# Own instruction orders for the first eight and the last seven steps of a pipelined four-layer kernel

## The chip, the cores and the metric

The kernel runs on one core of a Trainium2 chip. The metric is the device time of one launch in microseconds; lower is better. Before the change it was 1315.16 us, the median of three runs (1312.47 to 1316.79).

## What is computed

128 sequences of 64 tokens, 128 features each, pass through four residual blocks:

```python
x = x + _L0_xattn_ref(_layernorm(x), ctx, ctx, ...)        # a: one head of 128, softmax over 64 keys
x = x + _L0_ffn_ref(_layernorm(x), ...)                    # b, z: 8 heads, values and outputs mixed
                                                           #       by the best 2 of 5 gates
x = x + _L1_xattn_ref(_layernorm(x), ctx, ctx, mask, ...)  # c: 16 heads of 8
x = x + _L1_ffn_ref(_layernorm(x), ...)                    # d: quantised 128 -> 512, 3-tap convolution,
                                                           #       silu, quantised 512 -> 128
return x
```

## The kernel before

A tile is two sequences, 128 tokens on the 128 partitions; there are 64 tiles. The work of a tile is cut into *parts*, each a small function on one engine, whose names tell the block: `a_...`, `b_...` (with `z_...` for the gated output of b), `c_...`, `d_...`. PE is TensorE, DVE VectorE, ACT ScalarE, POOL GpSimd, SP the queue that issues the DMAs.

The tiles are software-pipelined by hand. A *program* is a list of pairs (lag, part) for one engine; in step n each part works on tile n - lag. Block a has lag 0, the front of b lag 1, its values lag 2, z and the front of c lag 3, the back of c and the quantiser and first matmuls of d lag 4, the rest of d lag 5. A tile thus takes six steps from loading to storing. Steps -1 to 7 are written out, steps 8 to 61 are a hardware loop that holds two steps, and steps 62 to 68 are written out again. In the written-out steps before, `step` goes through the same list as the loop does and leaves out the parts whose tile does not exist. Each engine runs its own list in order; a part waits on the semaphores that its `need` lines name, and everything queued behind it on that engine waits too.

What bounds the order is mostly that buffers are single. The eight PSUM banks are given to blocks: `bA` to a; `b0`, `b1`, `b2` to b and z; `c0`, `c1` to c; `d0`, `d1` to d. So the next tile's `b_turn` can only follow the copy-out `b_os`, the next `c_turn` only follows `c_end`, and `d_hidden` of a tile follows `d_end` of the one before.

Once only, and in pieces between the steps, the weights of blocks c and d are prepared: `first` (small casts), `late_sums` (sums of weights, after the DMAs of `late_weights`), `late_scales` (quantised weights), `late_taps` (the three convolution taps), `late_copies` and `late_rest` (turned weights). They are DVE and PE work in steps -1 to 4.

The parts that matter below: `b_vgates` (DVE) writes the gates `b_wv`; `b_vprod` (POOL) multiplies them out to `b_VP`; `b_vsum` (DVE, three adds) sums to `b_V`; `b_values` (PE) uses it; `b_os` (ACT) copies out `b_O`; `z_prod` (POOL) makes `z_P`; `z_sum` (DVE, three adds) sums it to `z_Z`. In d, `d_norm` to `d_unscale` (DVE) quantise, `d_turn` (PE) and `d_xt` (ACT) turn, `d_hidden` (PE) has seven matmul pieces, `d_tanh` (ACT), `d_silu`, `d_gabsmax`, `d_grsc`, `d_grcp`, `d_gscale` (DVE) quantise again, `d_turng` (PE), `d_gt` (ACT), `d_down` (PE), `d_end` (DVE) writes `y`.

Of the kernel before, what the change touches and what calls it, by code (L numbers as in the profile page):

```python
# [66 lines left out]
def moe_transformer(nc, x, ctx1024, mask, w, consts, out):  # L67
# [5 lines left out]
    with ExitStack() as ctx:  # L73
# [186 lines left out]
        def _(sp):  # L260
            def first(t, i):
                if once(t):
                    return
# [5 lines left out]
            def late(t, i):  # L269
                if once(t):  # L270
                    return
# [3 lines left out]
            def load(t, i):  # L275
                need(sp, "a_xb", t - 1)
                need(sp, "x_bn", t - 1)
                need(sp, "a_T", t - 1)
# [3 lines left out]
            def load1(t, i):  # L282
                need(sp, "c_ng", t - 1)
# [3 lines left out]
            def store(t, i):  # L287
                need(sp, "d_out", t + 1)
                sp.dma_start(out_rows[bass.ds(t * TOK, TOK), :], y[i][:, :]).then_inc(y_out[i], 16)

            run(sp, [
                (-1, load), (-1, first), (2, load1), (0, late), (5, store)])
# [4 lines left out]
        def _(pool):  # L297
# [10 lines left out]
            def first(t, i):  # L308
                if once(t):
                    return  # L310
                pool.wait_ge(w_a, 16 * len(a_weights))

            def late(t, i):
                if once(t):
                    return
# [38 lines left out]
            def c_bias_add(t, i):  # L354
                sig(nc.gpsimd.tensor_tensor(c_xb[:, :], x2[i][:, :], c_bias[:, :], ALU.add), "c_xb")

            rstd_x3 = rstd("x3")
            run(pool, [
                (-1, first), (5, rstd_x3), (4, c_bias_add), (2, b_vprod), (0, a_bias), (1, ln_pow), (1, late),
                (2, z_prod)])  # L360

        @block.scalar
        def _(act):
# [8 lines left out]
            def c_masks(t, i):  # L372
                sig(nc.scalar.activation(c_ng[:, :], mrow[i][:, :], ACT.Copy, bias=-MASK_BIG, scale=MASK_BIG), "c_ng")
# [44 lines left out]
            def c_vs(t, i):  # L418
                for b in range(2):
# [67 lines left out]
            def norm_of(k, tiles, o, done_, free):  # L487
# [11 lines left out]
            c_exps0, c_exps1, c_pt0, c_pt1 = c_exps(0, c0), c_exps(1, c1), c_pt(0, c0), c_pt(1, c1)  # L499
            run(act, [  # L500
# [3 lines left out]
                (3, c_masks), (3, c_qs), (3, c_vs), (0, a_exp)])  # L504

        @block.tensor
        def _(pe):
# [78 lines left out]
            def b_queries(t, i):  # L586
                for j in range(J0):
# [3 lines left out]
            def b_keys(t, i):  # L591
                for j in range(J0):
# [26 lines left out]
            def b_scores(t, i):  # L619
                need(pe, "b_K", t + 1)  # L620
# [15 lines left out]
            def c_scores(t, i):  # L636
# [463 lines left out]
```

## Time and profile before

| what | value |
|---|---|
| median of three runs | 1315.16 us |
| profiled execution, its own time | 1313.4 us |
| span of that execution's trace | 1311.5 us |
| PE busy, share of the span | 1183.2 us, 90% |
| DVE busy | 1125.4 us, 86% |
| ACT busy | 1001.2 us, 76% |
| POOL busy | 730.7 us, 56% |

The span runs from the first to the last instruction of the trace; the execution's own time is 1.9 us longer. The busy shares are means over three stages, the written-out beginning, the loop and the written-out end, which the trace must be asked for one by one. Times inside the trace count from the start of the span.

### The profile page before, as it was taken

The numbers are of one execution on the slowest core, as the hardware profiler recorded it, in microseconds if no ns is written. First come the engines' busy times: TensorE is split into PE (matmuls) and PEld (weight loads), VectorE is DVE, ScalarE is ACT, GpSimd is POOL, SyncE is SP. The second block draws the span as 40 slices with busy tenths as digits, with TensorE's granted clock in tenths as the row PEclk, the third lists the DMA queues.
The fourth block names the chain that finished last, engine by engine and source line by source line (L and its number), as shares of the span: only waits on it lengthen the run. The fifth ranks groups of instructions, "written<-read, shape, count | busy, mean of one in ns | idle before, by whom it ended". The sixth has DMA issues, their size and how long they took to land.

```text
span 1311.5 us, 36778 instructions
## 1 busy us (share of the span) xinstructions
PE 1183.2 (90%) x12884; PEld 870.6 (66%) x12884; DVE 1125.4 (86%) x3503; ACT 1001.2 (76%) x3586; POOL 730.7 (56%) x404
## 2 busy tenths in 40 slices
PE   3689999999999999999999999999999999999875
PEld 2566766766776676677667667766766776676642
DVE  4678998899899889989988998998898899898852
ACT  2478888788888878878887887888788787877742
POOL 1556556655655665565566556556655655655520
PEclk9799999999999999999999999999999999999976
DMA  3000000000000000000000000000000000000000
GB/s 86 11 10 17 12 17 16 8 16 16 12 12 16 16 8 16 16 11 14 16 16 8 16 16 12 13 16 16 8 16 16 10 14 16 16 8 14 10 3 6
DMA packets 45099, 19.72 MB, mean 15 GB/s; under 512 B 9541, under 2 KB 44679, under 8 KB 45066
## 3 DMA queue, kind: packets, MB, share of 16 engines
q1 hardware_dynamic: 44202, 19.03, 5.2%
q8 instruction: 19, 0.31, 0.1%
q10 hardware_dynamic: 864, 0.26, 0.1%
q14 instruction: 14, 0.11, 0.0%
HBM read 15.08 MB, written 4.19 MB: 15 GB/s over the span
## 4 chain that ended last, share of the span: by engine, by line
PE 51%; ACT 33%; DVE 8%; issue 4%; POOL 2%; SPq 1%; DMA 0%; DVEq 0%; POOLq 0%
PE bank L553 40%; ACT c_E L457 15%; PE bank L556 11%; ACT b_E L441 8%; ACT d_XP L370 3%; ACT b_PT L370 2%; POOL ln_r L330 2%; ACT b_O L370 2%; ACT b_xn L493 1%; DVE ln_mv L855 1%; ACT c_OT L370 1%; SPq L273 1%; DVE b_cmp L890 1%; DVE d_s L981 0%; DVE b_cmp L891 0%
## 5 line engine op out<-in xcount | busy, mean ns | idle before, releaser
L352 POOL TENSOR_TENSOR z_P<-b_O,b_cf 128x2560 f32<-128x2560 f32 x64 | 290.7, 4542 | 26.6 <-DVE b_cf L947 26.6
L344 POOL TENSOR_TENSOR b_VP<-b_wv,b_GX 128x2560 f32<-128x2560 f32 x64 | 286.6, 4479 | 23.5 <-DVE b_wv L907 23.5
L336 POOL TENSOR_TENSOR a_xb<-xin,a_bv 128x128 f32<-128x128 f32 x64 | 29.0, 453 | 402.2 <-DVE x L882 402.2
L457 ACT ACTIVATE c_E<-bank,c_max 128x64 f32<-128x64 f32 x1024 | 232.4, 412 | 1.1 <-DVE c_max L918 1.1
L553 PE MATMUL bank<-W1K,d_XP 128*128 128x512 f32 x384 | 189.1, 630 | 0.0
L370 ACT ACTIVATE b_O<-bank 128x260 f32<-128x260 f32 x128 | 42.6, 385 | 139.9 <-PE bank L553 139.9
L553 PEld LDWEIGHTS bank<-W1K,d_XP 128*128 128x128 f32 x384 | 70.0, 196 | 79.7 <-issue 79.7
L441 ACT ACTIVATE b_E<-bank,b_max 128x64 f32<-128x64 f32 x512 | 116.0, 410 | 3.4 <-DVE b_max L913 3.4
L330 POOL TENSOR_TENSOR ln_r<-ln_v,halfneg 128x3 f32<-128x3 f32 x68 | 58.6, 862 | 87.7 <-DVE ln_v L862 84.5
L925 DVE TENSOR_TENSOR z<-z_P 128x1280 f32<-128x1280 f32 x64 | 102.2, 1597 | 0.0
L918 DVE TENSOR_REDUCE c_max<-bank 128x8 f32<-128x512 f32 x128 | 87.7, 685 | 12.2 <-PE bank L553 12.2
L370 ACT ACTIVATE c_PT<-bank 128x512 f32<-128x512 f32 x128 | 90.2, 706 | 7.9 <-PE bank L556 7.9
L890 DVE TENSOR_TENSOR b_cmp<-bank,b_GX 128x64 f32<-128x64 f32 (+3 forms) x256 | 56.0, 223 | 36.5 <-ACT b_GX L370 36.5
L934 DVE TENSOR_TENSOR b_V<-b_VP 128x1024 f32<-128x1024 f32 x64 | 78.0, 1218 | 2.0 <-POOL b_VP L344 2.0
L556 PE MATMUL bank<-ident,c_E 128*128 128x128 f32 x512 | 77.8, 275 | 0.0
L370 ACT ACTIVATE d_XP<-bank 128x126 f32<-128x126 f32 (+1 forms) x192 | 39.2, 277 | 50.0 <-PE bank L556 50.0
L553 PE MATMUL bank<-b_K,b_Q 64*64 64x64 f32 x2048 | 73.5, 221 | 2.0 <-ACT b_K L370 2.0
L553 PE MATMUL bank<-b_V,b_PT 64*64 64x65 f32 x2048 | 74.6, 222 | 0.2 <-DVE b_V L938 0.2
L553 PE MATMUL bank<-c_V,c_PT 128*64 128x18 f32 x2048 | 71.3, 212 | 0.7 <-ACT c_PT L370 0.7
L556 PE MATMUL bank<-ident,z_Z 128*128 128x128 f32 x192 | 34.7, 291 | 40.7 <-ACT b_PT L370 38.7
L553 PE MATMUL bank<-c_KM,c_Q 32*64 32x256 f32 x1024 | 70.8, 391 | 0.0
L553 PEld LDWEIGHTS bank<-b_K,b_Q 64*64 64x64 f32 x2048 | 64.8, 134 | 9.0 <-issue 2.7
(172 smaller groups left out, 3368.1 us busy)
## 6 DMA issues: line engine op xcount, KB each, us to landing
cin<-ctx_dram SPq DMA_DIRECT2D x128, 64.0 KB, 1.9
xin<-x_dram SPq DMA_DIRECT2D x64, 64.0 KB, 1.8
out_dram<-y SPq DMA_DIRECT2D x64, 64.0 KB, 1.6
mrow<-mask_dram SPq DMA_DIRECT2D x64, 4.1 KB
m_wk<-m_wk_dram SPq DMA_DIRECT2D x1, 256.0 KB, 3.3
m_wq<-m_wq_dram SPq DMA_DIRECT2D x1, 256.0 KB, 3.6
w1raw<-w_dram SPq DMA_DIRECT2D x1, 256.0 KB
w2raw<-w_dram SPq DMA_DIRECT2D x1, 256.0 KB
```

The costliest lines, as they stand in the source:

```text
L330: sig(nc.gpsimd.tensor_tensor(ln_r[i][:, :], ln_v[:, :], halfneg[:, 0:1].broadcast_to([P, len(LN)]), ALU.pow), "ln_rstd")
L344: sig(nc.gpsimd.tensor_tensor(b_VP[:, :, :, :], g, v, ALU.mult), "b_VP")
L352: sig(nc.gpsimd.tensor_tensor(z_P[:, :, :, :], a, c, ALU.mult), "z_ZP")
L370: return sig(nc.scalar.activation(o, i_, ACT.Copy), name)
L441: last = nc.scalar.activation(b_E[:, g * SEQ:(g + 1) * SEQ], b0[:, g * SEQ:(g + 1) * SEQ], ACT.Exp, bias=b_max[:, g:g + 1])
L457: last = nc.scalar.activation(c_E[:, h, g % J4, g // J4, :], bk[:, g * SEQ:(g + 1) * SEQ], ACT.Exp, bias=c_max[:, h, g:g + 1])
L553: return nc.tensor.matmul(o, l, r, start=start, stop=stop)
L556: return nc.tensor.transpose(o, a, ident[:, :])
L890: v.tensor_tensor(b_cmp[:, :, 0:E - d, d - 1], raw[:, :, d:E], g[:, :, 0:E - d], ALU.is_gt)
L918: sig(v.tensor_reduce(c_max[:, b, :], bk[:, :].rearrange("p (j k) -> p j k", j=J1), AX, ALU.max, negate=True), f"c_max{b}")
L925: sig(v.tensor_tensor(z_1[:, :, :, :], z_P[:, :, 0:4, :], z_P[:, :, 4:8, :], ALU.add), "z_1")
L934: sig(v.tensor_tensor(b_V1[:, :, :, :], b_VP[:, :, 0:2, :], b_VP[:, :, 2:4, :], ALU.add), "b_V1")
```

## The change

The written-out steps no longer follow the loop's list. Each engine gets two new lists of pairs (tile, part): `fill`, which stands for steps -1 to 7, and `drain`, which stands for steps 62 to 68 and counts tiles from the end (-1 is tile 63). Every part is issued once per tile as before, so the instructions are the same and only their places differ; the lags of tiles against each other stay nearly the same too. The loop's lists keep their order; the once-only parts leave them.

Since the order around a part now differs, its waits do too. `edge` is a wait that is issued in the written-out steps only. In the loop some waits go (`z_ZP`, `a_O`, `a_recip`, `c_xb` on DVE; `b_V`, `b_OS0`, `a_x1`, `x_in`, `d_GTs` on PE; `x_bn`, `a_T` on SP) and some are added (`b_XT`, `z_ZT`, `b_Q` on PE; `c_in`, `c_S0`, `c_O` on ACT; `c_x3` on POOL; `d_out` on DVE).

```diff
+        def edge(eng, name, count):
+
+            if isinstance(count, int):
+                need(eng, name, count)
+
...
-        def step(program, n, par):
-
-            for lag, part in program:
-                t = n - lag
-                whole = part.__name__.startswith("ln_")
-                if not isinstance(n, int) or (LN_FROM <= t < LN_TO if whole else 0 <= t < TILES):
-                    part(t, (par + lag) % 2)
-
-        def once(t):
-
-            return not isinstance(t, int) or t > 0
+        def fill(eng, parts):
+
+            for t, part in parts:
+                part(t, t % 2)
 
         def run(eng, program):
 
             assert all(LAG_MIN <= lag <= LAG_MAX for lag, _ in program)
-            for n in range(LAG_MIN, LOOP_FROM):
-                step(program, n, n % 2)
             with eng.Fori(LOOP_FROM // 2, LOOP_TO // 2) as i:
                 for par in range(2):
-                    step(program, 2 * i + par, par)
-            for n in range(LOOP_TO, TILES + LAG_MAX):
-                step(program, n, n % 2)
+                    for lag, part in program:
+                        part(2 * i + par - lag, (par + lag) % 2)
+
+        def drain(eng, parts):
+
+            for k, part in parts:
+                part(TILES + k, k % 2)
...
             def c_masks(t, i):
+                act.wait_ge(c_in[i], tile_dmas(t, i))
+                need(act, "c_S0", t)
...
             def c_vs(t, i):
+                edge(act, "c_qkv", t + 1)
+                need(act, "c_O", t)
...
+                (1, b_masks), (0, z_sum), (1, b_vgates), (2, a_max), (1, b_maxes), (0, late_copies), (1, b_vsum),
...
+                (-2, a_xt), (-5, c_norm), (-3, b_norm), (-1, a_norm), (-5, c_xt), (-3, b_xt), (-5, c_masks),
+                (-2, a_qkvs), (-5, c_vs), (-3, b_gxs), (-5, c_qs), (-7, d_gt), (-3, b_tanh), (-2, a_exp), (-3, b_ks),
...
+                (-1, c_normalise), (-2, d_gscale), (-1, c_end), (-1, bn_x3), (-1, aggr_x3), (-1, vareps_x3),
```

The three added pieces at the end are from DVE's `fill`, ACT's `drain` and DVE's `drain`.

Three places show what moves. The first is DVE at the start of the program, after the small casts: `a_small` are block a's row maximum and its reciprocal for tile 0, `x_0` is the end of block a for it, `c_bvw`, `wstat` and `jmask` are `late_sums`, `c_bias` and the next `wstat` begin `late_scales`, and `w1q` and `w2q` are quantised weights. Before, `late_sums` (not shown) and all of `late_scales` stand ahead of the reciprocal:

```order
L781 TENSOR_TENSOR c_bias<-bank,c_bo 128x128
L783 TENSOR_SCALAR wstat<-bank 128x2
L784 RECIPROCAL wstat<-wstat 128x2
L786 TENSOR_SCALAR w1q<-w1raw,wstat 128x512
L787 TENSOR_SCALAR w1q<-w1q 128x512
L788 TENSOR_SCALAR w1q<-w1q,wstat 128x512
L789 TENSOR_SCALAR w2q<-w2raw,wstat 128x512
L790 TENSOR_SCALAR w2q<-w2q 128x512
L791 TENSOR_SCALAR w2q<-w2q 128x512
L876 RECIPROCAL a_small<-a_small 128x1
L830 BN_STATS st_x<-xin 128x6
L882 SCALAR_TENSOR_TENSOR x_0<-bank,a_small,a_xb 128x128
```

DVE behind the small casts with the change:

```order
L951 TENSOR_REDUCE a_small<-bank 128x1
L955 RECIPROCAL a_small<-a_small 128x1
L962 SCALAR_TENSOR_TENSOR x_0<-bank,a_small,a_xb 128x128
L909 BN_STATS st_x<-x_0 128x6
L857 TENSOR_SCALAR c_bvw<-ones,c_bv 128x128
L858 TENSOR_REDUCE wstat<-w1raw 128x1
L860 TENSOR_REDUCE wstat<-w2raw 128x1
L861 TENSOR_TENSOR jmask<-jmask 128x4
L934 BN_AGGR ln_mv<-st_x 128x2
```

Block a of tile 0 now ends ahead of the weights' work, and the statistics of its result stand right behind; `late_scales` comes after them.

The second place is PE in the first step of the end, from the last matmuls of block c's back (`c_OT`) on: `b_xn` and `m_wg` are `b_turn` and `b_gatevals` of tile 61, `c_xn`, `cin` and `c_XT` are `c_turn` and `c_proj` of tile 59, `a_XT` is `a_proj` of tile 62, and `d_g` is `d_turng`. Before:

```order
L553 MATMUL bank<-c_wo,c_OT 64x128 x4
L556 MATMUL bank<-ident,b_xn 128x128
L553 MATMUL bank<-a_XT,a_wq 128x128
L553 MATMUL bank<-a_XT,a_wk 128x128
L553 MATMUL bank<-a_wv,a_XT 128x128
L556 MATMUL bank<-ident,c_xn 128x128
L556 MATMUL bank<-ident,cin_1 128x128
L553 MATMUL bank<-m_wg,b_XT 128x400
L556 MATMUL bank<-ident,d_g 128x128 x4
```

The same stretch of PE with the change:

```order
L599 MATMUL bank<-c_wo,c_OT 64x128 x4
L599 MATMUL bank<-a_XT,a_wq 128x128
L599 MATMUL bank<-a_XT,a_wk 128x128
L599 MATMUL bank<-a_wv,a_XT 128x128
L602 MATMUL bank<-ident,c_xn 128x128
L602 MATMUL bank<-ident,cin_1 128x128
L602 MATMUL bank<-ident,b_xn 128x128
L599 MATMUL bank<-c_XT,c_wq 128x128
L599 MATMUL bank<-c_XT,c_wk 128x128
L599 MATMUL bank<-c_wv,c_XT 128x128
L599 MATMUL bank<-m_wg,b_XT 128x400
```

Tile 59's front of c has moved ahead of tile 61's front of b; ACT's list above moves the same way, and `d_turng` follows much later.

The third place is the very end of PE, the last tile's back of c and the last two tiles' d. Before:

```order
L556 MATMUL bank<-ident,c_ON 128x128
L553 MATMUL bank<-c_wo,c_OT 64x128 x4
L556 MATMUL bank<-ident,d_g 128x128 x4
L556 MATMUL bank<-ident,d_q 128x128
L553 MATMUL bank<-W2T,d_GT 128x128 x4
L553 MATMUL bank<-CB,onesb 128x512
L553 MATMUL bank<-W1K,d_XP 128x512 x3
```

The same stretch of PE with the change:

```order
L602 MATMUL bank<-ident,c_ON 128x128
L599 MATMUL bank<-c_wo,c_OT 64x128 x4
L602 MATMUL bank<-ident,d_g 128x128 x4
L599 MATMUL bank<-W2T,d_GT 128x128 x4
L602 MATMUL bank<-ident,d_q 128x128
L599 MATMUL bank<-CB,onesb 128x512
L599 MATMUL bank<-W1K,d_XP 128x512 x3
```

On PE only `d_down` of tile 62 (`W2T`) has moved ahead of tile 63's `d_turn` (`d_q`); what lets `d_turng` start is on DVE, whose list above has tile 62's `d_gscale` ahead of tile 63's `c_end`.

## Rows read from the trace of the kernel before

**Rows 1.** The page: granted PE clock by fortieths; the last chain's shares by engine

```profile
PEclk9799999999999999999999999999999999999976
...
PE 51%; ACT 33%; DVE 8%; issue 4%; POOL 2%; SPq 1%; DMA 0%; DVEq 0%; POOLq 0%
```

**Rows 2.** Windows: stretch, length, busy time of each engine, PE clock, DMA

```profile
8.86:148.00 139.14, 108.37 (x1122) 83.00 (x1122) 104.12 (x330) 86.04 (x304) 71.32 (x37) 0.94 0.07 20
148.00:1181.90 1033.90, 973.19 (x10860) 720.36 (x10856) 933.21 (x2917) 841.08 (x3025) 611.90 (x325) 1.00 0.05 14
1181.90:1309.50 127.60, 101.65 (x915) 67.20 (x910) 86.52 (x250) 72.06 (x257) 43.84 (x26) 0.84 0.03 8
```

**Rows 3.** Timeline, DVE: start, length; `d_end` of steps 7, 61, 65 and 67

```profile
147.66 0.35 DVE L1032 SCALAR_TENSOR_TENSOR y<-bank,d_s,x 128x128 f32<-128x128 f32 x1
...
1181.56 0.35 DVE L1032 SCALAR_TENSOR_TENSOR y<-bank,d_s,x 128x128 f32<-128x128 f32 x1
...
1258.99 0.35 DVE L1032 SCALAR_TENSOR_TENSOR y<-bank,d_s,x 128x128 f32<-128x128 f32 x1
...
1297.26 0.35 DVE L1032 SCALAR_TENSOR_TENSOR y<-bank,d_s,x 128x128 f32<-128x128 f32 x1 [0.87 <-PE bank L553]
```

**Rows 4.** Timeline of the start: in brackets, idle time before and what ended it

```profile
16.43 0.29 DVE L770 TENSOR_SCALAR c_bvw<-ones,c_bv 128x128 f32<-128x128 f32 x1 [5.56 <-DMA m_wo<-m_wo_dram]
...
22.98 0.35 DVE L882 SCALAR_TENSOR_TENSOR x<-bank,a_small,a_xb 128x128 f32<-128x128 f32 x1
...
25.22 0.16 DVE L867 SCALAR_TENSOR_TENSOR ln_n<-ln_mv,ln_r 128x3 f32<-128x3 f32 x1 [0.97 <-POOL ln_r L330]
...
32.19 4.48 POOL L344 TENSOR_TENSOR b_VP<-b_wv,b_GX 128x2560 f32<-128x2560 f32 x1 [7.00 <-DVE b_wv L907]
```

**Rows 5.** Timeline of step 3, and all of `z_sum`'s first adds (min/median/max ns)

```profile
47.69 4.48 POOL L344 TENSOR_TENSOR b_VP<-b_wv,b_GX 128x2560 f32<-128x2560 f32 x1 [0.37 <-DVE b_wv L907]
...
50.38 3.13 DVE L925 TENSOR_TENSOR z<-z_P 128x1280 f32<-128x1280 f32 x1
...
54.82 1.22 DVE L934 TENSOR_TENSOR b_V<-b_VP 128x1024 f32<-128x1024 f32 x1
...
L925 DVE TENSOR_TENSOR z<-z_P x64: 1482/1558/3135, 50.4 to 1259.9; 128x1280 f32<-128x1280 f32 x64
```

**Rows 6.** Chain in order of time, step 3 into 4: start, length, work

```profile
62.05 0.50 ACT b_xn L493
```

**Rows 7.** A group of the page (busy, mean ns, idle before); SP's register moves

```profile
L370 ACT ACTIVATE d_XP<-bank 128x126 f32<-128x126 f32 (+1 forms) x192 | 39.2, 277 | 50.0 <-PE bank L556 50.0
...
L289 SPq MOVE out_dram<-y x54: 29/29/29, 167.2 to 1182.0; - x54
```

**Rows 8.** Timeline of step 62: block b's front on ACT

```profile
1192.27 0.49 ACT L493 ACTIVATE b_xn<-x,ln_n,ln_r 128x128 f32<-128x128 f32 x1
...
1194.78 0.52 ACT L370 ACTIVATE b_GX<-bank 128x400 f32<-128x400 f32 x1
```

**Rows 9.** Timeline and chain: `d_hidden` in steps 64 and 65; the clock, by windows

```profile
1239.84 2.84 PE L553 MATMUL bank<-W1K,d_XP 128*128 128x512 f32 x6
...
1259.49 5.83 PE bank L553 x7
...
1239.00:1251.00 12.00, 9.52 (x124) 6.70 (x119) 10.13 (x23) 8.66 (x33) 4.05 (x3) 1.00 0.05 13
1251.00:1264.00 13.00, 10.63 (x41) 5.68 (x42) 8.16 (x19) 5.96 (x25) 4.36 (x3) 0.51 0.02 6
```

**Rows 10.** Timeline of step 67: the second-last tile's d, the last tile's d

```profile
1290.89 0.29 DVE L976 TENSOR_TENSOR x<-bank,c_xb 128x128 f32<-128x128 f32 x1 [0.60 <-PE bank L553]
...
1292.41 1.12 PE L556 MATMUL bank<-ident,d_g 128*128 128x128 f32 x4 [1.56 <-DVE d_g L1023]
...
1293.57 0.69 ACT L471 ACTIVATE d_GT<-bank,neground 128x512 bf16<-128x512 f32 x1 [3.98 <-PE bank L556]
...
1294.36 0.41 DVE L1006 TENSOR_SCALAR bank<-x,st_x 128x128 f32<-128x128 f32 x1 [1.73 <-ACT d_GT L471]
```

More of the change, by code:

```diff
@@ L733, in _ @@
             c_turnp0, c_turnp1 = c_turnp(0, c0), c_turnp(1, c1)
-            run(pe, [
-                (4, c_turnp0), (3, z_turn), (4, late_end), (4, c_turnp1), (1, a_mix), (3, z_down), (3, late_rest),
-                (4, c_values), (2, b_values), (4, c_turno), (0, a_turn), (0, first), (2, late_taps), (4, c_down),
-                (1, b_turn), (0, a_proj), (3, c_turn), (1, b_gatevals), (5, d_turng), (0, a_scores),
-                (0, late_sums), (3, c_proj), (1, b_queries), (1, b_keys), (3, c_scores), (4, d_turn), (5, d_down),
-                (1, b_scores), (0, a_turnp), (4, d_hidden), (1, b_turnp)])
+            fill(pe, [
+                (0, first), (0, a_turn), (0, a_proj), (0, a_scores), (0, a_turnp), (0, a_mix), (1, a_turn),
+                (0, late_sums), (1, a_proj), (0, b_turn), (0, b_gatevals), (0, b_keys), (0, b_queries), (1, a_scores),
+                (0, b_scores), (0, b_turnp), (1, a_turnp), (0, late_taps), (1, a_mix), (0, b_values), (2, a_turn),
+                (2, a_proj), (1, b_turn), (1, b_gatevals), (2, a_scores), (1, b_queries), (1, b_keys), (1, b_scores),
+                (2, a_turnp), (1, b_turnp), (2, a_mix), (0, z_turn), (0, late_rest), (0, z_down), (1, b_values),
+                (3, a_turn), (3, a_proj), (2, b_turn), (0, c_turn), (2, b_gatevals), (3, a_scores), (0, c_proj),
+                (2, b_queries), (2, b_keys), (0, c_scores), (2, b_scores), (2, b_turnp), (3, a_turnp), (0, c_turnp0),
+                (1, z_turn), (0, c_turnp1), (3, a_mix), (1, z_down), (0, c_values), (2, b_values), (4, a_turn),
+                (0, c_turno), (4, a_proj), (3, b_turn), (0, c_down), (3, b_gatevals), (1, c_turn), (4, a_scores),
+                (3, b_queries), (0, late_end), (1, c_proj), (3, b_keys), (4, a_turnp), (1, c_scores), (0, d_turn),
+                (3, b_scores), (0, d_hidden), (3, b_turnp), (1, c_turnp0), (2, z_turn), (1, c_turnp1), (4, a_mix),
+                (2, z_down), (1, c_values), (3, b_values), (1, c_turno), (5, a_turn), (1, c_down), (4, b_turn),
+                (5, a_proj), (2, c_turn), (4, b_gatevals), (2, c_proj), (0, d_turng), (5, a_scores), (4, b_queries),
+                (4, b_keys), (2, c_scores), (0, d_down), (1, d_turn), (4, b_scores), (1, d_hidden), (5, a_turnp),
+                (4, b_turnp), (2, c_turnp0), (3, z_turn), (2, c_turnp1), (5, a_mix), (3, z_down), (2, c_values),
+                (4, b_values), (2, c_turno), (6, a_turn), (2, c_down), (5, b_turn), (6, a_proj), (3, c_turn),
+                (5, b_gatevals), (1, d_turng), (6, a_scores), (3, c_proj), (5, b_queries), (5, b_keys), (3, c_scores),
+                (2, d_turn), (1, d_down), (5, b_scores), (6, a_turnp), (2, d_hidden), (5, b_turnp), (3, c_turnp0),
+                (4, z_turn), (3, c_turnp1), (6, a_mix), (4, z_down), (3, c_values), (5, b_values), (3, c_turno),
+                (7, a_turn), (3, c_down), (6, b_turn), (7, a_proj), (4, c_turn), (6, b_gatevals), (2, d_turng),
+                (7, a_scores), (4, c_proj), (6, b_queries), (6, b_keys), (4, c_scores), (3, d_turn), (2, d_down),
+                (6, b_scores), (7, a_turnp), (3, d_hidden), (6, b_turnp)])
@@ L1044, in _ @@
             run(dve, [
                 (2, b_maxes), (4, c_max1), (3, z_sum), (2, b_vsum), (3, z_end), (-1, bn_x), (1, a_end), (3, bn_x2),
-                (4, c_recips), (1, bn_x1), (3, aggr_x2), (-1, aggr_x), (1, aggr_x1), (4, c_normalise),
-                (1, ln_vareps), (5, d_silu), (2, b_recips), (1, ln_negmean), (2, b_coef), (3, late_rest),
-                (0, late_sums), (5, d_gabsmax), (-1, first), (5, d_grsc), (4, c_end), (4, bn_x3), (5, d_grcp),
-                (5, d_gscale), (4, aggr_x3), (1, late_taps), (2, late_copies), (4, vareps_x3), (1, b_compare),
@@ L1050, in _ @@
-                (0, a_max), (0, late_scales), (1, b_ranks), (3, c_spread), (1, b_masks), (4, d_norm),
-                (1, b_vgates), (4, d_absmax), (4, d_rsc), (4, d_rcp), (4, d_scale), (4, d_unscale), (3, c_max0),
-                (0, a_recip), (5, d_gcoef), (5, d_end)])
+                (4, c_recips), (1, bn_x1), (3, aggr_x2), (-1, aggr_x), (1, aggr_x1), (4, c_normalise), (1, ln_vareps),
+                (5, d_silu), (2, b_recips), (1, ln_negmean), (2, b_coef), (5, d_gabsmax), (5, d_grsc), (4, c_end),
```

218 lines of the change are left out of this document (173 added, 45 removed).

## The prediction

> **What bounds the kernel now.** I read the page first: its chain that ended last lies 51% on PE and 33% on ACT, and the PE clock falls only in the second fortieth and at the end [rows 1]. Then the windows of the three stages [rows 2]. In the loop PE works 973.19 of 1033.90 us, 94%, at the full clock; between the `d_end` of step 7 and that of step 61 lie 54 steps in 1033.9 us, 19.15 us each [rows 3]. A step gives one tile, so the ten tiles' worth of work outside the loop would take 191 us at that pace. It takes 277.6 us: 148.0 up to the `d_end` of step 7 and 129.6 behind that of step 61. Of the 86 us between, 8.9 are the start before the first matmul [rows 2]; most of the rest is one tile's latency at either end, which no order removes, since a tile still passes through six steps. So the orders can win only what engines wait for each other inside the early and the late steps. I followed those waits in the timeline, in the order of the program, and set the new lists against it, part by part, with the traced durations.
>
> **The start, steps 0 to 2.** DVE waits 5.56 us for the last weights' DMA and then does `late_sums` at 16.43, while block a's scores of tile 0 are ready; `a_end` comes only at 22.98, behind `late_scales`, and the normalisation of its result at 25.22 [rows 4]. In the new list `a_end` comes first. But PE now also waits for `w_b` ahead of tile 0's first matmul, which I put at 0.7 us, and `late_sums` (its DMAs stand where they stood in SP's queue) and `late_scales` still precede `ln_negmean` on DVE. So of the 6 us by which `a_end` is early, most go back: `ln_negmean` comes at about 23.9, 1.3 us early. The gates follow `late_taps` on DVE as before, with one row maximum less ahead of them, and tile 0's `b_vprod` starts at 30.75 instead of 32.19 [rows 4]. Term: -1.4 us; between -2.5 (the maximum of what `ln_negmean` could win) and -0.5.
>
> **Steps 2 and 3.** Here the row shows a collision. POOL's `b_vprod` of tile 1 runs from 47.69 to 52.17; the first add of `z_sum` starts at 50.38 and takes 3.13 us where it takes 1.48 at the least, and ends 1.34 us after POOL does; `b_vsum` can begin only at 54.82 [rows 5]. In the new list `z_sum` of tile 0 stands ahead of `b_vgates`, which releases `b_vprod`: POOL is idle during the adds, `b_vprod` starts later, by my count at 48.95, and `b_vsum` begins at 53.5 with nothing between. The page "SBUF — State Buffer" of the Trainium skill, in its section "SBUF: two separate sides", says that a GpSimd operation and a DVE operation with two SBUF inputs hold the shared port pair one at a time, each for the whole instruction; the 3.13 us agree with it. By that rule the adds are best moved away from `b_vprod`, and without it the same move would only hold `b_vprod` up by 1.3 us. From the rows alone the turn is worth 1.3 us at `b_vsum`, on top of which PE no longer does `late_rest` and `late_taps` in front of `b_values` and `b_turn`. Against that stands that `late_rest` now lies between `z_turn` and `z_down`, in front of the statistics of the next layer. At tile 2's `b_norm`, 62.05 before [rows 6], I count 2.0 us won if PE is at the lower clock there and 2.95 at the higher; I take 2.5, so the term of these two steps is another -1.1.
>
> **Steps 4 to 7.** In step 4 three late-weight operations stand on DVE in front of `c_end`, and ACT does tile 3's and tile 5's normalisations before `c_ot`; one such normalisation is 0.49 us [rows 8]. That puts the front of c back by between nothing and 1.2 us; I take +0.65. Steps 5 to 7 have the loop's order but for `c_proj`, and can at best fall from what they take to the loop's 19.15; I give them -0.35. The beginning together: -2.2 us, between -4.0 and -0.8.
>
> **The loop.** Same parts, same order. PE and DVE lose waits, ACT gains two or three a step. ACT waits for PE ahead of `d_xt` anyway, 50.0 us in 64 steps or 0.78 us each [rows 7], and the new waits stand ahead of that with their semaphores long since set. The nearest row for an instruction that computes nothing is SP's register move, 29 ns [rows 7]: 54 steps of it are 1.6 us. I take nothing, between -1.6 and +1.6.
>
> **The end, steps 62 to 64.** This is where the new order looks worse. The front of c of tile 59 goes ahead of the front of b of tile 61 on PE, and on ACT the normalisation of tile 63 and the copies of a and c go ahead of `b_gxs`. DVE does `d_silu` and `d_gabsmax` before the reciprocals too. Counted through, `b_norm` moves from 1192.27 to 1193.3 and `b_gxs` from 1194.78 to 1196.1 [rows 8]; `b_vprod`, the quantiser of d and the exponentials follow, and the step ends 1.4 us late. The next two have the same kind of order but less to do, and the delay neither goes nor grows much. Term: +1.4, between nothing and 4.2, which is 1.4 in each of three steps.
>
> **Steps 65 and 66.** From here on there is no block a, then no b, and the chain through c and d decides: `d_end` to `d_end` from 1258.99 to 1297.26 is 38.3 us for two steps [rows 3], as long as full steps. In the new list `d_gscale` comes before `c_end`, `d_turng` before `c_turn` in step 65, and `rstd_x3` before `z_prod` on POOL. So PE has no gap between `c_turn` and `c_proj`, and `d_norm` comes earlier. At the lower clock I count that step 65 ends 0.5 us ahead of the old one, at the higher 1.3; with the 1.4 made up, the term is -1.9 to -2.7, and I take -2.3. Step 66 depends on the clock: seven pieces of `d_hidden` take 5.83 us where six take 2.84 at the full clock, and PE stood at 0.51 of it from 1251 on, that is at 1.2 of its 2.4 GHz, after stretches in which it waited for c and d [rows 9]. If the clock stays down, step 66 wins 0.3 us, if it stays up one step longer 2.8. Since the gaps ahead of it in step 65 shrink but do not vanish, I take the middle, -1.5. The page "TensorE: Matmul & The Clock Gate", section "What's actually happening", says that the throttled state is the default and activity releases it; by that rule an order with fewer PE gaps keeps more of the tail fast, and a step 65 without them would be worth the 2.8.
>
> **Step 67.** Tile 62's `d_gscale` stood behind tile 63's `c_end` (1290.89), its `d_turng` came at 1292.41, `d_gt` at 1293.57, and tile 63's `d_norm` waited for it until 1294.36 [rows 10]. In the new list `d_gscale` is done when `c_down` ends, so `d_turng` can follow at once: 1.5 us. `d_hidden` of tile 62 no longer waits for a `d_end` that stands behind a row maximum, 0.7 us; the two `c_pt` precede less, 0.5 us; and `d_end` stands behind the quantiser, 0.4 us. Together -3.1; it is one chain without other work beside it, so I give it -2.0 to -3.5. Step 68 is a bare chain of one tile and stays. The end together: +1.4 - 2.3 - 1.5 - 3.1 = -5.5, between -1.5 and -9.
>
> **The sum** against the profiled execution's own 1313.4 us, which is 1.8 us under the median of the three runs: 1313.4 - 2.2 + 0 - 5.5 = 1305.7, rounded to 1306 us. Differences within 0.3%, 4 us, are about what a measurement of this kernel cannot tell from none.
>
> **The rivals.**
> *More is won than I can see (0.20).* The clock stays up through steps 65 and 66 and each of steps 1 to 4 closes its PE waits as the beginning's upper bound has it: -4.0 - 9 = -13, and a second full-clock `d_hidden` another -2.5: about 1298 us. For it: PE's share is 78% and 80% of the two ends against 94% in the loop [rows 2]. Against it: the lags are kept, so the latency chains stay.
> *It comes to nothing (0.22).* The delay of steps 62 to 64 adds up to its bound of 4.2 us, and the clock is down in step 66: -2.2 + 4.2 - 2.3 - 0.3 - 3.1 = -3.7, 1309.7 us or more. For it: the same order in three successive steps. Against it: step 64 has no block a, which leaves room on ACT.
> *Slower (0.08).* The loop pays for ACT's added waits, since the chain is 33% on ACT [rows 1]. From 0.22 us a step on, 54 steps take more than 11.7 us, which eats the 7.7 and passes 4 us of loss; at 0.25 us it would be 1319 us. Against it: 0.78 us of waiting behind them in each step, and waits taken from PE.
> My forecast, 1301 to 1309.4 us, has 0.50.
>
> **The numbers.** Below 1298 I leave about one in ten, above 1314 less than one in ten; that takes in the case that comes to nothing and the near half of the larger gain. Faster by over 0.3% are the forecast and the larger gain, 0.70; within 0.3% the case that comes to nothing, 0.22; slower 0.08.
>
> **What would show it.** In the new trace the loop's step should be 19.1 to 19.2 us. Tile 0's `b_vprod` should start near 30.8 and the first add of tile 0's `z_sum` take about 1.5 us with POOL idle beside it; the `d_end` of step 7 should come at about 145.8. In the step behind the loop `b_gxs` should come about 1.3 us later against the `d_end` of step 61 than before; behind `c_end` of tile 63 `d_turng` should already have begun. The prediction is wrong if the loop's step moves by more than 0.1 us, if the `d_end` of step 7 comes over 2 us away from 145.8, or if the time from the `d_end` of step 61 to the end of the trace is not 120 to 128 us.

## The result, and the profile after it

The changed kernel takes 1307.99 us, the median of 8 runs (1305.25 to 1311.19); the kernel before, in 8 runs, 1316.73 us (1312.47 to 1320.07). The ratio is 0.9939, 95% interval 0.9919 to 0.9958: faster, by 8 us. The kernel before has a scatter of its own: in 32 runs beside the first four variants below ten took 1308.8 to 1309.6 us, with a mean granted clock of 0.980 or 0.981, and 22 took 1313.3 to 1315.4, with 0.973 to 0.975. The profiled execution's own time is 1305.55 us; 1306 was predicted.

The page of the changed kernel, the two lines that answer to [rows 1]: the granted PE clock by fortieths, and the shares of the last chain.

```profile
PEclk9899999999999999999999999999999999999996
...
PE 50%; ACT 33%; DVE 7%; issue 5%; POOL 3%; SPq 0%; DMA 0%; DVEq 0%; POOLq 0%
```

The windows of its three stages, with the columns of [rows 2]:

```profile
8.86:146.15 137.29, 109.36 (x1122) 84.39 (x1122) 103.36 (x327) 85.41 (x304) 71.54 (x38) 0.95 0.08 21
146.15:1181.50 1035.35, 966.72 (x10860) 718.66 (x10856) 931.01 (x2917) 841.32 (x3025) 611.62 (x324) 1.00 0.05 14
1181.50:1301.75 120.25, 97.33 (x916) 65.15 (x910) 86.72 (x250) 71.57 (x257) 44.29 (x27) 0.90 0.03 9
```

The timeline of DVE with the `d_end` of steps 7, 61 and 68 (start, length):

```profile
145.81 0.35 DVE L1114 SCALAR_TENSOR_TENSOR y<-bank,d_s,x 128x128 f32<-128x128 f32 x1
...
1181.16 0.35 DVE L1114 SCALAR_TENSOR_TENSOR y<-bank,d_s,x 128x128 f32<-128x128 f32 x1
...
1301.39 0.35 DVE L1114 SCALAR_TENSOR_TENSOR y<-bank,d_s,x 128x128 f32<-128x128 f32 x1 [2.48 <-PE bank L599]
```

Against [rows 2, 3] the beginning is 1.85 us shorter, the loop 1.45 us longer and the end, which now has a mean clock of 0.90 instead of 0.84, 7.3 us shorter. Where in the end, the windows from `d_end` to `d_end` tell: steps 62 to 64 in one row, then 65, 66, 67 and 68. First of the kernel before:

```profile
1181.56:1238.77 57.21, 52.25 (x588) 38.44 (x586) 51.09 (x157) 44.44 (x160) 33.16 (x18) 1.00 0.04 11
1238.77:1258.99 20.22, 15.88 (x165) 10.67 (x160) 14.85 (x36) 11.53 (x44) 8.64 (x5) 0.81 0.03 8
1258.99:1278.72 19.73, 14.92 (x100) 9.01 (x100) 11.20 (x30) 8.83 (x34) 1.82 (x3) 0.76 0.01 4
1278.72:1297.26 18.54, 11.76 (x65) 6.42 (x65) 6.44 (x20) 6.13 (x24) 0.55 (x1) 0.59 0.01 4
1297.26:1309.08 11.82, 7.19 (x15) 3.00 (x15) 2.93 (x7) 1.47 (x4) 0.00 (x0) 0.64 0.02 6
```

And of the changed kernel:

```profile
1181.16:1240.18 59.02, 52.98 (x578) 38.56 (x573) 50.91 (x156) 43.76 (x157) 32.61 (x19) 1.00 0.04 12
1240.18:1255.76 15.58, 12.42 (x150) 8.97 (x150) 13.56 (x33) 11.06 (x42) 6.03 (x4) 1.00 0.03 6
1255.76:1271.89 16.13, 12.57 (x100) 8.52 (x100) 11.14 (x32) 8.62 (x32) 5.43 (x5) 0.84 0.02 5
1271.89:1289.74 17.85, 12.70 (x83) 6.44 (x83) 8.18 (x27) 6.58 (x25) 0.56 (x1) 0.69 0.02 5
1289.74:1301.39 11.65, 7.01 (x16) 3.01 (x16) 2.92 (x9) 1.90 (x5) 0.00 (x0) 0.65 0.02 6
```

Steps 62 to 64 are 1.8 us longer. Step 65 is 4.6 us shorter and wholly at the full clock, step 66 is 3.6 us shorter, step 67 only 0.7. A caution on this marker: `d_end` itself has moved in the lists. Counted between the starts of `d_hidden`'s six pieces, whose place has not moved much (1239.84, 1260.00, 1279.73, 1298.27 before; 1241.97, 1258.27, 1276.01, 1291.25 after), steps 65, 66 and 67 are 3.9, 2.0 and 3.3 us shorter. By the same starts steps 62 to 64 are 2.5 us longer (58.28 us from the `d_end` of step 61 before, 60.81 after), and the last stretch, whose six pieces take 4.28 us instead of 4.96, is 0.7 us shorter.

### The profile page after: what moved, and what is told of

It is laid out like the page before. It is cut to its first block, busy times and chain, and to the rows that moved or that the text cites. A ratio compares the mean times of both kernels' runs of the same rounds, so it can differ in the third digit from the quotient of the medians.

```text
span 1303.8 us, 36624 instructions
## 1 busy us (share of the span) xinstructions
PE 1173.4 (90%) x12884; PEld 868.2 (67%) x12884; DVE 1123.0 (86%) x3503; ACT 1000.3 (77%) x3586; POOL 731.3 (56%) x404
## 3 DMA queue, kind: packets, MB, share of 16 engines
HBM read 15.08 MB, written 4.19 MB: 15 GB/s over the span
## 4 chain that ended last, share of the span: by engine, by line
PE 50%; ACT 33%; DVE 7%; issue 5%; POOL 3%; SPq 0%; DMA 0%; DVEq 0%; POOLq 0%
PE bank L599 39%; ACT c_E L474 15%; PE bank L602 11%; ACT b_E L458 8%; ACT d_XP L383 3%; ACT b_PT L383 2%; POOL ln_r L330 2%; ACT b_O L383 1%; ACT b_xn L510 1%; DVE ln_mv L934 1%; ACT c_OT L383 1%; DVE b_cmp L970 1%; DVE ln_n L946 0%; DVE bank L1088 0%; DVE b_cmp L971 0%
## 5 line engine op out<-in xcount | busy, mean ns | idle before, releaser
L599 PE MATMUL bank<-W1K,d_XP 128*128 128x512 f32 x384 | 185.6, 620 | 0.0
L599 PE MATMUL bank<-c_wo,c_OT 64*64 64x128 f32 x512 | 42.6, 280 | 32.6 <-ACT c_OT L383 32.5
```

Source lines behind the costliest of these rows:

```text
L599: return nc.tensor.matmul(o, l, r, start=start, stop=stop)
```

## The experiments

All variants are the changed kernel with lists altered; those with `keep` in their name have additional matmuls on PE. The diffs of whole lists are given in short. `old(engine, steps)` stands below for the list that the order of before gives for those steps; each part is still issued once per tile. Each ratio is to the kernel before, run on the same chip: its medians there were 1314.04 us (the first four variants), 1316.36 (the next four, on another chip) and 1314.80 (the last four). The changed kernel was not run again beside them, so a comparison with its 0.9939, and one between these groups, rests on ratios alone.

**Which end of the program wins, and do the loop's waits cost?** Three kernels: the old order at both ends (so that only the waits are new), at the end alone, and at the beginning alone.

```diff
-            drain(pe, [(-6, c_turnp0), (-5, z_turn), ...])      # both_old, end_old: on all engines
+            drain(pe, old(pe, 62 to 68))
-            fill(pe, [...])                                     # both_old, start_old: on all engines
+            fill(pe, old(pe, -1 to 7))
```

> The waits alone: the changed kernel with the order of before at both ends, so that only the waits differ from before. In the profiles the loop of the changed kernel takes 1035.35 us where that of before takes 1033.90. Theory: ACT's added waits cost nothing, and the 1.45 us come mostly from how often b_masks on DVE is held up by POOL's c_bias_add (11 of 54 steps against 8, 0.28 us each). Then this kernel takes what before takes, within 1 us, and its loop's step is 19.10 to 19.13 us in every step in which b_masks takes 0.2 us. Rival: the waits cost 0.027 us a step; then every step is longer and the kernel takes 1.5 us more than before.

> The changed kernel with the order of before in steps 62 to 68: the new beginning alone. Theory: the beginning is worth 1.85 us (d_end of step 7 at 145.8) and the rest stays: 1.9 us less than before, ratio 0.9986; from the d_end of step 61 to the end of the trace 129.5 us. Rival: a gain at the beginning moves where the loop stands against the collisions of DVE and POOL, and is lost or doubled there: anything from 0 to 5 us less, with a loop that is not 1034 to 1036 us long.

> The changed kernel with the order of before in steps -1 to 7: the new end alone. Theory: the end is worth 7.3 us by itself, ratio 0.9945, with d_hidden of tile 61 at the full clock (2.84 us for six pieces) as in the changed kernel. Rival: which of the late d_hidden meet the full clock depends on the moment and not on the order; then the gain lies anywhere from 4 to 8 us and step 65 shows a lower clock again.

Measured: both_old 0.9998 (0.9980 to 1.0017), end_old, the new beginning alone, 0.9981 (0.9965 to 0.9996), start_old, the new end alone, 0.9957 (0.9941 to 0.9974). That is 0, 2.5 and 5.7 us, and the product is 0.9936: the parts add up, and the waits by themselves make no difference that can be measured, to within 2.5 us. In both_old's profile the loop took 1035.77 us, with `b_masks` held up in 11 steps; the other steps took 19.13 us on average, where before has 19.11, so this profile alone would fit the rival. But end_old has the same loop: there `b_masks` was held up in no step, the steps took 19.09 us on average and the loop 1030.71, less than before. So the waits do not make every step longer. In start_old step 65 took 15.58 us, as in the changed kernel, so the new end keeps step 65 at the full clock behind the old beginning too; the six pieces of tile 61's `d_hidden`, which the `d_end` of step 65 cuts off, took 4.77 us there, so that this part of the expectation did not hold.

**The collision in the loop.** The timeline of the changed kernel at two steps, DVE's `b_masks` and POOL's `c_bias_add`:

```profile
296.38 0.48 DVE L981 TENSOR_SCALAR b_mask<-b_rank 128x80 f32<-128x80 f32 x1
...
296.34 0.46 POOL L356 TENSOR_TENSOR c_xb<-x,c_bias 128x128 f32<-128x128 f32 x1
...
334.90 0.20 DVE L981 TENSOR_SCALAR b_mask<-b_rank 128x80 f32<-128x80 f32 x1
...
334.86 0.55 POOL L356 TENSOR_TENSOR c_xb<-x,c_bias 128x128 f32<-128x128 f32 x1
```

Whichever gets through, the other is longer: DVE's by 0.28 us, behind which `d_norm`, the quantiser and `d_turn` stand, and such a step is 19.39 us long instead of 19.12. Which one it will be cannot be told from the recorded starts: POOL's stands 0.02 to 0.04 us ahead in 53 of the loop's 54 steps, and DVE was held up in 11. In bias_later POOL does something else at that time:

```diff
             run(pool, [
-                (5, rstd_x3), (4, c_bias_add), (2, b_vprod), (0, a_bias), (1, ln_pow), (2, z_prod)])
+                (5, rstd_x3), (2, b_vprod), (4, c_bias_add), (0, a_bias), (1, ln_pow), (2, z_prod)])
```

> The changed kernel with c_bias_add behind b_vprod on POOL in the loop, so that POOL does nothing while DVE does b_masks. Theory: b_masks takes 0.2 us in all 54 steps of the loop, no step of the loop is longer than 19.2 us, and the kernel takes 11 times 0.28 us less, 3 us, than the changed one: 1305 us where that has 1308. Rival: c_bias_add then stands in front of ln_pow or beside another operation of DVE, which is held up in its place: no change or some us more.

Measured: 0.9943 (0.9924 to 0.9962), which is not apart from the changed kernel's 0.9939. In its profile `b_masks` took 0.2 us in all 54 steps, as expected, and the loop 1030.69 us. The rival was half right: `c_bias_add` now runs beside `z_sum`'s first add and takes 1.70 us, but hardly anything waits for it: PE once, 0.9 us, where it was 0.7 in the changed kernel. So the mechanism is shown and its price for the whole kernel is not: the loop takes 1030.7 us in these profiles with no such step and up to 1035.8 with 11, but how many there are differs from one execution to the next, and end_old had none with POOL's order unchanged.

**Steps 62 to 64 against steps 65 to 68.**

```diff
-            drain(pe, [...])
+            drain(pe, old(pe, 62 to 64) + [the rest in the new order])     # tail_new, on all engines
+            drain(pe, [parts of 62 to 64 in the new order] + old(pe, 65 to 68))   # head_new
```

> The changed kernel with steps 62 to 64 in the order of before and only what belongs to steps 65 to 68 in the new order. Theory: the new order of steps 62 to 64 costs, and that of 65 to 67 wins 6.9 us by the prediction; so the cost of 1.4 us (1.8 in the profile of the changed kernel, 59.0 us from the d_end of step 61 to that of step 64 against 57.2) comes off: ratio to before about 0.993, a trace that ends 118.5 us behind the d_end of step 61. Rival: what steps 62 to 64 do later is what leaves work beside the chain of step 65 and keeps PE at the full clock; then step 65 takes 18 to 20 us again, PE shows 0.8 or less there and the kernel is 2 to 4 us slower than the changed one.

> The counterpart: only what belongs to steps 62 to 64 in the new order, steps 65 to 68 in that of before, the new beginning. Theory: 1.4 to 1.8 us slower than with the order of before at the whole end (ratio to before 0.9981 there), so 0.999 to 1.000; d_end of step 64 comes 58.6 to 59.0 us behind that of step 61. Rival: the new order of steps 62 to 64 is what wins step 65, and this kernel is at 0.995 to 0.997.

Measured: tail_new 0.9904 (0.9882 to 0.9926), head_new 1.0014 (0.9998 to 1.0030). Against the changed kernel and against end_old, both pairs say the same: the new order of steps 62 to 64 costs 0.0035 and 0.0033, about 4.5 us, and that of 65 to 68 wins 0.0075 and 0.0077, about 10 us. The intervals leave 2 to 7 us for the cost, and head_new and end_old were run on different chips. Both rivals fall: step 65 took 14.61 us at clock 1.00 in tail_new, and 20.05 us in head_new. Tail_new is faster than its theory had it (0.993), head_new slower (0.999 to 1.000). Seven profiles have the new order in steps 62 to 64. In four of them the three steps take 59.0 us; in three (start_old, bias_later, last_old) they take 60.3 to 60.6, and there the last 11 us of step 64 have a mean clock of 0.85 instead of 1.00. With the old order it is 57.2 to 57.6 in all seven. Another 1.0 us shows only in step 65, which takes 15.58 us in the changed kernel and 14.61 in tail_new, where its own order is the same.

**The last d of the second-last tile.**

```diff
-                (-2, d_silu), ..., (-1, c_recips), (-1, c_normalise), (-2, d_gscale), (-1, c_end), ...
+                (-1, c_recips), (-1, c_normalise), (-2, d_silu), ..., (-1, c_end), (-1, bn_x3), (-2, d_grcp),
+                (-2, d_gscale), ...
```

This is DVE's part of the edit; on PE `d_down` of tile 62 goes behind `d_turn` of tile 63 again.

> The changed kernel with the last stretch of DVE's list (from the last c_max1) and of PE's (from the last c_down) in the order of before: d_gscale of tile 62 behind c_end of tile 63 again, d_end ahead of nothing new. Theory: in the changed kernel d_gscale starts at 1284.48, d_turng at 1286.00 and d_norm of tile 63 at 1287.91; with this order d_gscale starts behind c_end at 1286.9, d_norm about 1.7 us later than in the changed kernel, and the time from the d_hidden of tile 62 to that of tile 63 goes from 15.2 us to about 17. Rival: c_end and the layer statistics of tile 63 decide anyway, and it stays within 0.3 us of 15.2.

The timeline of the changed kernel (DVE's `d_gscale`, PE's `d_turng`, `c_end` of tile 63, its `d_norm`), which answers to [rows 10]:

```profile
1284.48 0.74 DVE L1105 TENSOR_SCALAR d_g<-bank,d_s 128x512 f32<-128x512 f32 x1
...
1286.00 0.66 PE L602 MATMUL bank<-ident,d_g 128*128 128x128 f32 x4
...
1286.11 0.29 DVE L1056 TENSOR_TENSOR x<-bank,c_xb 128x128 f32<-128x128 f32 x1 [0.88 <-PE bank L599]
...
1287.91 0.41 DVE L1088 TENSOR_SCALAR bank<-x,st_x 128x128 f32<-128x128 f32 x1 [0.53 <-POOL st_x L323]
```

And of last_old:

```profile
1285.24 0.29 DVE L1057 TENSOR_TENSOR x<-bank,c_xb 128x128 f32<-128x128 f32 x1 [0.64 <-PE bank L599]
...
1285.96 0.75 DVE L1106 TENSOR_SCALAR d_g<-bank,d_s 128x512 f32<-128x512 f32 x1
...
1286.77 1.12 PE L602 MATMUL bank<-ident,d_g 128*128 128x128 f32 x4 [1.56 <-DVE d_g L1106]
...
1288.72 0.41 DVE L1089 TENSOR_SCALAR bank<-x,st_x 128x128 f32<-128x128 f32 x1 [1.73 <-ACT d_GT L488]
```

From `c_end` to `d_norm` it is 1.80 us in the one and 3.48 in the other (3.47 before): the 1.7 us of the expectation, and what `d_norm` waits for changes from POOL's statistics to ACT's `d_gt`. Between the starts of the six pieces of the last two `d_hidden` it is 15.24 and 16.11 us, less than the expected 17: in last_old the first of them met the full clock (2.84 us for the six pieces, 5.07 in the changed kernel). The median, 0.9949 (0.9933 to 0.9965), is 1.3 us more than the changed kernel's, inside the intervals.

**The collision in step 3.**

```diff
-                (1, b_masks), (0, z_sum), (1, b_vgates), (2, a_max), (1, b_maxes), (0, late_copies), (1, b_vsum),
+                (1, b_masks), (1, b_vgates), (2, a_max), (1, b_maxes), (0, z_sum), (0, late_copies), (1, b_vsum),
```

> The changed kernel with z_sum of tile 0 behind b_vgates and b_maxes of tile 1 on DVE, as before the change; all else as changed. Theory of the prediction: b_vprod of tile 1 starts 2.5 us earlier, the first add of z_sum takes about 3 us again instead of 1.48, b_vsum of tile 1 begins later by about 1.3 us, at 54 to 54.5, and what follows comes later by that. Rival: since POOL begins 2.5 us earlier too, what the add loses the product wins, b_vsum begins at 52.5 to 53.5 as in the changed kernel (53.17), and the turn was worth nothing.

The timeline of the changed kernel, which answers to [rows 5]:

```profile
45.59 1.48 DVE L1005 TENSOR_TENSOR z<-z_P 128x1280 f32<-128x1280 f32 x1
...
48.65 4.48 POOL L344 TENSOR_TENSOR b_VP<-b_wv,b_GX 128x2560 f32<-128x2560 f32 x1 [3.13 <-DVE b_wv L987]
...
53.17 1.23 DVE L1014 TENSOR_TENSOR b_V<-b_VP 128x1024 f32<-128x1024 f32 x1 [2.60 <-POOL b_VP L344]
```

And of zsum_back:

```profile
47.51 4.48 POOL L344 TENSOR_TENSOR b_VP<-b_wv,b_GX 128x2560 f32<-128x2560 f32 x1 [1.11 <-DVE b_wv L987]
...
49.74 3.60 DVE L1005 TENSOR_TENSOR z<-z_P 128x1280 f32<-128x1280 f32 x1
...
55.84 1.22 DVE L1014 TENSOR_TENSOR b_V<-b_VP 128x1024 f32<-128x1024 f32 x1
```

The add that starts beside the product ends at 53.34, 1.35 us behind the product's end, as before the change (1.34): of its 1.48 us it gets next to nothing done while POOL works. `b_vsum` comes 2.7 us later, of which 0.8 us is that tile 1's block b begins later in this execution (its `ln_negmean` at 41.47 instead of 40.64). In the profile this is kept: `b_norm` of tile 2 comes at 61.94 instead of 59.71, and the `d_end` of step 7 at 148.26 instead of 145.81. But the median is 0.9926 (0.9901 to 0.9951), no slower than the changed kernel, and among profiles of one and the same beginning that `d_end` scatters by 4.7 us (below). Step and mechanism are right; the worth for the whole is not shown.

**How much of the end is the clock?** In keep_old and keep_new PE gets 84 turns of the identity in the places where it waits in steps 65 to 68; they write a bank that nothing reads any more. Keep_old is end_old with these turns, keep_new the changed kernel with them.

```diff
+            def keep(n):
+                def part(t, i):
+                    need(pe, "a_x1", TILES)
+                    for _ in range(n):
+                        turn(bA[:, 0:P], ident[:, :])
+                return part
...
+                ... (-1, keep4), (-2, c_turno), (-1, keep2), (-2, c_down), (-1, keep4), (-1, c_turn), ...
```

> New beginning, the end in the order of before, and in steps 65 to 68 PE gets 84 turns of the identity into the bank of block a, which nothing reads any more, in front of the parts for which it waits there; the outputs are those of the reference. Theory: what steps 65 to 67 win in the changed kernel is for the larger part the clock; with PE busy in its waits the three late d_hidden take 2.84 us for six pieces instead of 5.2 to 5.5, 5.0 to 5.3 and 4.9, which is 7 us, c_scores and c_proj another 1 to 2, and the trace ends 119 to 121 us behind the d_end of step 61 instead of 127.7: ratio to before 0.991 to 0.994. Rival: the new order wins by what follows what, not by the clock; then this kernel stays at 125 us or more there, and at 0.997 or above, even if d_hidden gets faster.

> The changed kernel with the same 84 turns of the identity at the same parts; the outputs are those of the reference. Theory: the two d_hidden that are still slow in the changed kernel (5.07 and 4.28 us for six pieces) fall to 2.84, c_scores of the last two tiles win 0.9 us each where slow, and the end takes 115 to 116.5 us instead of 120.2: ratio to before 0.990 to 0.991. Rival: the turns stand in front of late work and cost as much as they give: 119 to 121 us.

Measured: keep_old 0.9890 (0.9870 to 0.9911), keep_new 0.9895 (0.9876 to 0.9913). The old order with the clock nearly everywhere up is faster than the new one without the turns (0.9939). The windows of keep_old, steps as above:

```profile
1181.22:1238.50 57.28, 52.25 (x588) 38.44 (x586) 51.01 (x156) 44.52 (x160) 33.22 (x18) 1.00 0.04 11
1238.50:1257.50 19.00, 15.52 (x183) 10.88 (x177) 14.76 (x36) 11.44 (x44) 8.65 (x5) 1.00 0.03 8
1257.50:1273.58 16.08, 13.11 (x117) 8.76 (x117) 11.20 (x30) 8.64 (x34) 1.83 (x3) 1.00 0.02 5
1273.58:1288.66 15.08, 11.51 (x89) 8.54 (x89) 6.44 (x21) 6.55 (x25) 0.56 (x1) 0.89 0.02 7
1288.66:1297.49 8.83, 7.22 (x43) 4.70 (x41) 2.93 (x8) 1.28 (x2) 0.00 (x0) 1.00 0.03 7
```

And of keep_new:

```profile
1180.41:1239.39 58.98, 52.95 (x577) 38.56 (x573) 50.96 (x156) 43.69 (x157) 32.58 (x19) 1.00 0.04 12
1239.39:1255.74 16.35, 13.76 (x163) 10.29 (x163) 13.57 (x34) 10.99 (x42) 6.38 (x4) 1.00 0.02 6
1255.74:1270.85 15.11, 13.20 (x119) 8.78 (x119) 11.06 (x32) 8.63 (x31) 5.08 (x5) 1.00 0.02 5
1270.85:1285.16 14.31, 11.99 (x109) 7.74 (x109) 8.19 (x27) 6.30 (x24) 0.56 (x1) 1.00 0.02 7
1285.16:1294.35 9.19, 7.60 (x44) 5.01 (x44) 2.92 (x9) 1.90 (x5) 0.00 (x0) 1.00 0.02 7
```

The end, from the `d_end` of step 61 to the last one, falls from 127.5 us before to 116.3 in the old order, more than expected, and from 120.2 to 113.9 in the new (115 to 116.5 expected). So with the clock up the two orders are 2.3 us apart in these profiles, and not apart by the medians; of the 7.3 us that the change won in the profile, 5.0 are that less of the end runs at the lower clock. The turns are not free, so this split is rough: in the new order step 65, which was at the full clock without them, takes 16.35 us instead of 15.58, while the old order takes 19.00 us with them and also in both_old, where its clock was up without them. Less these 0.8 us it is 3.1 for the order and 4.2 for the clock.

**The versions that follow.** Tail_bias is tail_new with POOL's loop as in bias_later; tail_bias_keep is tail_bias with the 84 turns, and "the kernel before" in its expectation means tail_bias. Their edits are those shown above.

> A version from what has been seen so far, without extra work on PE: steps 62 to 64 in the order of before, steps 65 to 68 in the new one, and c_bias_add behind b_vprod in the loop. Theory: the ratio 0.9904 of the first two, less what the collisions of b_masks cost in the loop (the loop takes 1030.7 us without them and 1031.7 to 1035.8 with them): 0.988 to 0.990, and faster than both kernels. Rival: the collisions come by chance and are as often absent, so nothing is added: 0.990 to 0.991.

> The kernel before with the 84 turns of the identity besides; the outputs are those of the reference. Theory: the end falls from 115.2 us to 112 to 113.5, since one late d_hidden of 4.7 us and what stands round it go to the full clock: 0.986 to 0.988. Rival: the clock is up for most of this end already and the turns delay what follows them: no better than without.

Measured: tail_bias 0.9903 (0.9884 to 0.9922), as its rival said: nothing added to tail_new, though its profile has no step with `b_masks` held up. tail_bias_keep 0.9861 (0.9842 to 0.9880), 1295.93 us beside 1314.80 before: the fastest here. Its end takes 111.63 us, 2.3 less than keep_new's, which is what the new order of steps 62 to 64 costs when the clock is full: 1.4 in these steps and 0.9 in step 65.

## Why the prediction was right, point by point

**The sum** held: 1305.7 against 1305.55. That it comes so close is luck. In the profile the beginning is -1.85 us (-2.2 predicted), the loop +1.45 (0) and the end -7.3 (-5.5): errors that cancel. By the medians the three terms are -2.5, 0 and -5.7, each with 2 to 2.5 us to either side. Inside the end two terms were too small in opposite directions, the delay of steps 62 to 64 and the gain of step 65.

**The beginning.** The steps came where they were put: `b_vprod` of tile 0 at 30.59 (30.75), the add 1.48 us long, `b_vsum` of tile 1 at 53.17 (53.5), `b_norm` of tile 2 at 59.71 (59.5), `d_end` of step 7 at 145.81 (145.8). The 0.7 us put down for PE's wait ahead of the first matmul, which no row showed, were 0.4: it begins at 9.24 instead of 8.86. Such agreement is partly luck. The profiles of this order (without zsum_back) have that `d_end` between 145.48 and 150.18, mean 147.3 of ten, and three of the ten lie over 2 us from 145.8, the bound that was to show the prediction wrong; those of the old order at 147.66, 150.51 and 150.64, mean 149.6. The difference of the means, 2.3 us, agrees again. PE's clock differs between them, as the windows of two executions with the same list up to step 7 show, the changed kernel's and then bias_later's, the one at 145.81 and the other at 150.18:

```profile
36.00:41.00 5.00, 4.33 (x51) 3.89 (x50) 3.18 (x10) 1.87 (x6) 1.32 (x3) 0.79 0.04 12
41.00:46.00 5.00, 4.00 (x26) 2.85 (x24) 2.23 (x13) 2.37 (x8) 4.53 (x1) 1.00 0.18 47
```

```profile
36.00:41.00 5.00, 3.49 (x40) 2.91 (x38) 3.32 (x7) 0.66 (x3) 1.31 (x2) 0.50 0.02 3
41.00:46.00 5.00, 4.16 (x13) 2.68 (x12) 0.44 (x3) 2.40 (x9) 4.17 (x1) 0.50 0.21 56
```

**The loop.** "I take nothing, between -1.6 and +1.6": +1.45 in the profile, and no difference in the medians. About 0.8 of the 1.45 is the collision of `b_masks` with `c_bias_add`, 11 times instead of 8, which I had not seen in the trace before; the rest is 0.01 to 0.02 us a step, whose cause stays open. That the added waits are not its cause is what end_old's shorter loop says.

**Steps 62 to 64.** The mechanism was right: `b_norm` comes 1.4 us later against the `d_end` of step 61 (1.0 counted) and `b_gxs` 1.7 (1.3), by the rows of ACT that answer to [rows 8]:

```profile
1193.29 0.48 ACT L510 ACTIVATE b_xn<-x,ln_n,ln_r 128x128 f32<-128x128 f32 x1
...
1196.12 0.50 ACT L383 ACTIVATE b_GX<-bank 128x400 f32<-128x400 f32 x1
```

The size, +1.4, was 1.8 in the profile by `d_end`, 2.5 by the starts of `d_hidden`, and about 4.5 by the medians, whose intervals reach both sides of my bound of 4.2. By `d_hidden` step 62 alone was 2.0 us late and the next two added 0.5. That step 64 can also lose the clock, for another 1.3 us, was not in the bound.

**Steps 65 and 66.** Step 65 is the term that was furthest off in size. I had 1.9 to 2.7, the 0.5 of the lower clock or the 1.3 of the higher, each with "the 1.4 made up", and took 2.3. Between the `d_hidden` it was 3.9. Part of this is the step before: what was made up was 2.5, not 1.4, and beyond that the step won 1.3 us by these starts, which is what I had counted for the higher clock. Two kernels in the old order split the 3.9. Before, the stretch takes 20.16 us; in keep_old 18.73, and in both_old, whose clock was up in step 65 without any turns, 18.94; in the new order it takes 16.30. So of the 3.9 the clock is 1.2 to 1.4 us, and the order, the delay made up among it, 2.4 to 2.6. Step 65 of both_old:

```profile
1243.98:1262.98 19.00, 13.42 (x165) 9.21 (x160) 14.77 (x37) 11.34 (x44) 8.65 (x5) 0.99 0.03 8
```

What failed, then, is the size of the delay, and that I took the middle between the two clocks for a step that ran at the full one. In all seven profiles of the new order of this step without turns the clock is 1.00 in it; in the four of the old order it is 0.81 twice, 0.97 and 0.99. Why, is shown in part. PE's wait in front of `d_turng` goes, as the rows of the kernel before, of the changed one and of both_old show:

```profile
1252.05 1.11 PE L556 MATMUL bank<-ident,d_g 128*128 128x128 f32 x4 [0.68 <-DVE d_g L1023]
```

```profile
1252.52 0.65 PE L602 MATMUL bank<-ident,d_g 128*128 128x128 f32 x4
```

```profile
1257.28 0.66 PE L603 MATMUL bank<-ident,d_g 128*128 128x128 f32 x4 [0.67 <-DVE d_g L1108]
```

But both_old has the same wait and kept the clock, so this one wait does not decide. That filling PE's waits keeps the clock up is shown, by keep_old and keep_new; that it was these waits in step 65 is not. For step 66 the middle, -1.5, was about right: it won 2.0, with a mean clock of 0.84. The rule of the Trainium skill cited there ("TensorE: Matmul & The Clock Gate", "What's actually happening"), that activity releases the throttle, agrees with the runs: clock 1.00 through steps 65 to 68 in keep_new, whose waits are filled, where the changed kernel has 0.84, 0.69 and 0.65 in steps 66 to 68.

**Step 67.** -3.1 was predicted, -3.3 measured; the 1.5 us for `d_turng` were 1.7. With the turns the orders differ by only 2.2 (15.08 and 12.90 between the `d_hidden` of keep_old and keep_new), so part of this, too, is a clock that fell less. Step 68, which was to stay, is 0.7 us shorter by the clock of its `d_hidden`, and takes 2.5 to 3.0 us less with the turns.

**The rivals.** That more is won (1298) did not happen, for the clock still falls in step 66; its mechanism is real, since with the waits filled the same order gets 1301.5 us on a chip that takes 1314.8 before. That it comes to nothing did not happen either: it had 3.7 us of gain, and the interval leaves 5.5 at the least. Its delay of 4.2 us in steps 62 to 64 may be real, but steps 65 to 68 won more than I had. Slower by ACT's waits: excluded by both_old.

## What to carry to other kernels

At the end of a pipeline, order and clock are one question: a list that closes the waits of TensorE wins once by the waits and again by the clock, and here the clock was more than half of what the new end won in the profile. Before rearranging such an end by hand, fill the waits with idle turns into a free bank and see what is left. Here that alone took the kernel from 0.9981 to 0.9890, more than the change's new end (0.9939) and no less than the best order without turns (0.9903); both together gave 0.9861. In this kernel the last full steps, in which all engines are still fed, were better left in the loop's order.

## What the runs showed that was not expected

A vector operation of 0.20 us can take 0.48 beside a GpSimd operation of 0.46, and a GpSimd operation of 0.46 takes 1.70 beside a vector add of 1.57: they hold each other up both ways. The page "SBUF — State Buffer" of the Trainium skill, in "SBUF: two separate sides", says that of a GpSimd operation and a DVE operation that needs the port pair they share, whichever starts first keeps the pair for the whole instruction. The rows agree that one of the two gives way; which one starts first they do not resolve, since POOL's recorded start is ahead by 0.02 to 0.04 us whether DVE was held up or not. In a loop with single buffers such a collision of 0.28 us recurs in some steps and not in others, and loops of identical code took 1030.7 to 1035.4 us (end_old, the changed kernel).
